# Two blocks of y^T accumulated side by side over x1's own columns and stored untransposed, with one low part of the head moved ahead of statistics

## The chip, the cores and the metric

The kernel runs as one program on all 8 cores of one Trainium2 chip. Each core computes its own 64 of the 512 output columns and reads the whole adjacency matrix. The metric is the device time of the slowest core, in microseconds, as the median of several runs.

## The reference

N is 2048 nodes and D is 512 features. With h(x) = relu(layernorm(x)):

```python
h = jnp.maximum(_layernorm(x), 0.0)
x = x + (adj @ (h @ weight) + bias)                 # layer 0; computed as (adj @ h) @ weight
h = jnp.maximum(_layernorm(x), 0.0)
S = (adj + adj.T) * 0.5 + eye;  d = where(sum(S, 1) > 0, sum(S, 1) ** -0.5, 0)
x = x + (adj @ (d[:, None] * S * d[None, :])) @ h   # layer 1; Coefficient2 is adj itself
```

Layer 1 is evaluated from the right: g = d * h, then z = d * (S g), then y = adj z, and the output is x1 + y, where x1 is what layer 0 left.

## The kernel before, in words

**Tiles.** A row tile has 128 nodes (16 tiles, `NT`), a block has 512 nodes (4 blocks, `NB`), and a group is two row tiles (8 groups, `NG`). `adj_t` holds the transposed adjacency by block and group, 512 KB for each of the 32 pairs (block, group).

**Head.** SyncE's queue loads x by tiles (0 to 3) and then by pairs of tiles (`HEAD`, L31), among loads of adjacency groups. VectorE takes the layernorm statistics (`bn_stats` L655, `bn_aggr` L661), ScalarE the root, the centered tile and the high part `h_hi` (L541), and VectorE the low parts: `h_lo` for each tile (`split_h`, L695) and `a_lo` for each group (`split_a`, L651). TensorE first runs `WARM_UP` = 32 small matmuls on the identity (L437 and L438), then the two tiles of group 0 in plain fp32 (L388), then the steps of layer 0 in three fp32r products each (L373 to L375). The step of group 1 needs `h_lo` of tile 2 (and 3 later), the step of group 2 that of tile 4. On VectorE the order is: low part of group 1, statistics of tile 4, low part of tile 2, statistics of tile 5, low part of tile 3, then `bn_aggr` of tiles 4 and 5.

**Middle.** For each block layer 0 makes t = h^T adj^T in four PSUM banks and multiplies it by the weight (`times_w`). Between its steps VectorE adds adj and adj^T for S, and TensorE sums z^T = g^T S (`add_z`, L429). VectorE also makes `fold` (L858), two identities stacked, in a spare part of `xb`.

**End.** The last `add_z` calls fill two banks with z^T. ScalarE copies each to SBUF (L629), TensorE turns it (`turn_z`, L460), and VectorE scales it into `z_own` (L904), from which `z_ready` counts two halves. Then `last` (L477, matmul L485) computes y^T of one block at a time: for each group it runs two matmuls with a stationary of 64 columns, the even tile of the group into partitions 0 to 63 of a bank and the odd tile into partitions 64 to 127, so that a block's sum lies in two halves. The order is the list `LAST` (L49). The last block is done in two column halves. When a block is done, ScalarE copies the bank to SBUF (L633), TensorE multiplies it by `fold` (`turn_y`, L491, L460), which adds the halves and turns them at once, VectorE adds x1's own columns (L911), and SyncE stores the part (L353). There are five parts (`Y_PARTS`, L52): three blocks and two halves of the last one. The waits of each engine are counts on semaphores (`y_done`, `y_copied`, `y_turned`, `y_ready`).

**Loads of the end.** `LOADED` (L54) is the order in which SyncE loads the 25 groups of adjacency that `last` uses and that no step left in SBUF. Their places follow from their number in this order, and some wait until a step of layer 0 has used what lay there.

Of the kernel before, what the change touches and what calls it, by code (L numbers as in the profile page):

```python
# [5 lines left out]
FP32 = mybir.dt.float32  # L6
FP32R = mybir.dt.float32r
ALU = mybir.AluOpType
# [15 lines left out]
RAWS, TRS, SUMS = 3, 3, 9  # L24
WARM_UP = 32
EPS = 1e-5
# [15 lines left out]
for _t in SYM_ORDER:  # L42
# [5 lines left out]
FIRST_GROUPS, OTHER_GROUPS = (0, 1, 4, 5), (2, 3, 6, 7)  # L48
LAST = [(b, g) for gs in (FIRST_GROUPS, OTHER_GROUPS) for b in range(2) for g in gs] + \  # L49
    [(b, g) for b in (2, 3) for g in range(NG)]  # L50

Y_PARTS = [(0, 0, BT), (1, 0, BT), (2, 0, BT), (3, 0, 2), (3, 2, BT)]  # L52

# [3 lines left out]
def build_program():  # L57
    nc = bass.Bass("TRN2", target_bir_lowering=False)
    x = nc.dram_tensor("x", [N, D], FP32, kind="ExternalInput").ap()
    adj_t = nc.dram_tensor("adj_t", [NB, NG, P, GK * BW], FP32, kind="ExternalInput").ap()  # L60
# [3 lines left out]
    bias = nc.dram_tensor("bias", [1, D], FP32, kind="ExternalInput").ap()  # L64
    out = nc.dram_tensor("out", [NB, P, BT, OWN], FP32, kind="ExternalOutput").ap()

    x_tiles = x.rearrange("(t p) d -> t p d", p=P)
    x_pairs = x.rearrange("(g k p) d -> g p k d", k=GK, p=P)
    w_tiles = weight.rearrange("(c p) d -> c p d", p=P)
# [43 lines left out]


    fold = xb[:, 0, 3 * OWN:4 * OWN]

    h_raw = sum_raw[:, 4:6, :].rearrange("p h (t d) -> p (h t) d", d=D)
    h_plain = sum_raw[:, 8, :].rearrange("p (t d) -> p t d", d=D)
    w_raw = sum_raw[:, 6:8, :].rearrange("p h (c d) -> p (h c) d", d=D)
    result = late[:, LATE_RES, :].rearrange("p (b t n) -> p b t n", b=NB, n=OWN)  # L120

# [5 lines left out]
    with nc.psum_tensor("acc", [P, 8, 512], FP32) as acc, nc.Block() as block:  # L127
# [3 lines left out]
        Z_BANK, Z_TURN_BANK = 4, 6  # L131
        Y_BANK, TURN_BANK = (0, 1, 2, 3), (4, 5, 6, 7)

# [31 lines left out]
        z_turned, z_ready = sem("z_turned"), sem("z_ready")  # L165
        y_done, y_copied, y_turned, y_ready = sem("y_done"), sem("y_copied"), sem("y_turned"), sem("y_ready")

# [33 lines left out]

        def late_slot(u):

            b, g = LAST[u]
            if b == NB - 1 and g > 0:
                view, of, fills = raw_slot(NG * b + g)
                return view, of, 16 * fills
            u = LOADED.index((b, g))
            if u < 5:
                view = late[:, (10, 3, 11, 4, 12)[u], :]  # L210
            elif u < 7:
                view = late[:, 5 + NG * (u - 5), :]
            elif u < 11:
                view = tr_raw[:, u - 7, :] if u < 10 else late[:, 2, :]
            elif u < 15:
                view = late[:, 6 + (u - 11) // 2 + (u - 11) % 2 * NG, :]
            elif u < 19:
                view = late[:, LATE_A + u - 15, :]
            else:
                view = late[:, LATE_T + u - 19, :]  # L220
            return view, late_in[u], 16

        @block.sync
        def _(sp):
# [23 lines left out]
            def load_late(u):  # L248
                b, g = LOADED[u]
                view, of, _ = late_slot(LAST.index((b, g)))  # L250
                sp.dma_start(view, adj_t[b, g, :, :]).then_inc(of, 16)

            def load_x_tile(t, landed):
                sp.dma_start(xb[:, t, :], x_tiles[t, :, :]).then_inc(landed, 16)  # L254

# [11 lines left out]
            for i, (c0, c1) in enumerate(HEAD):  # L267
                if i < 3:
                    continue
                sp.dma_start(xb[:, c0:c1, :], x_pairs[c0 // 2, :, :, :]).then_inc(x_in[i], 16)  # L270
                load_group(i - 1)
                for c in W_LOADS.get(i, ()):
                    sp.dma_start(w_raw[:, c, :], w_tiles[c, :, :]).then_inc(w_in[c], 16)
# [75 lines left out]
            for u in range(19, len(LOADED)):  # L349
                load_late(u)  # L350
            for i, (b, t0, t1) in enumerate(Y_PARTS):
                sp.wait_ge(y_ready, i + 1)
                sp.dma_start(out[b, :, t0:t1, :], result[:, b, t0:t1, :]).then_inc(out_done, 16)  # L353
            sp.wait_ge(out_done, 16 * len(Y_PARTS))

# [15 lines left out]
        def _(pe):  # L371
# [81 lines left out]

            def turn(to, of, by, ready, blocks=range(BT)):


                n = by.shape[1]
                for i in blocks:
                    for half in range(0, P, OWN):
                        ins = nc.tensor.matmul(acc[half:half + OWN, to, i * n:(i + 1) * n],  # L460
                                               of[:, i, half:half + OWN], by, start=True, stop=True)
                ins.then_inc(ready, 1)

            def turn_z(m):
                pe.wait_ge(z_copied, m + 1)
                turn(Z_TURN_BANK + m, uppers[:, NB - 1, :, m * P:(m + 1) * P], identity, z_turned)

# [8 lines left out]

            def last(u, cols, to):  # L477
                b, g = LAST[u]
                pe.wait_ge(z_ready, 1 + (g in OTHER_GROUPS))
                view, of, landed = late_slot(u)  # L480
                pe.wait_ge(of, landed)
                if g == 0:
                    pe.wait_ge(x1_ready, NT - BT + b + 1)
                for k in range(GK):
                    ins = nc.tensor.matmul(acc[OWN * k:OWN * (k + 1), to, cols], z_own[:, GK * g + k, :],  # L485
                                           view[:, k * BW + cols.start:k * BW + cols.stop],
                                           start=g == 0, stop=g == NG - 1)
                if g == NG - 1:
                    ins.then_inc(y_done, 1)

            def turn_y(b):  # L491
                pe.wait_ge(y_copied, b + 1)
                if b == 2:
                    pe.wait_ge(z_ready, 1)
                turn(TURN_BANK[b], uppers[:, b, :, 0:P], fold, y_turned)

            whole, n = slice(0, BW), len(LAST) - NG
            for u in range(n):
                if u == 2:
                    turn_z(1)  # L500
                last(u, whole, Y_BANK[LAST[u][0]])
                if LAST[u] == (1, NG - 1):
                    turn_y(0)
                if LAST[u] == (2, 2):
                    turn_y(1)

            for h in range(2):
                if h:
                    pe.wait_ge(y_copied, 1)
                for g in range(NG):  # L510
                    last(n + g, slice(h * BW // 2, (h + 1) * BW // 2), Y_BANK[h - 1])
                    if g == 4 and h == 0:
                        turn_y(2)
                    if g == 4 and h == 1:
                        pe.wait_ge(y_copied, NB)
                        pe.wait_ge(z_ready, 2)
                        turn(TURN_BANK[NB - 1], uppers[:, NB - 1, :, 0:P], fold, y_turned, (0, 1))
            pe.wait_ge(y_copied, NB + 1)
            pe.wait_ge(y_ready, 1)
            turn(TURN_BANK[0], uppers[:, NB - 1, :, 0:P], fold, y_turned, (2, 3))  # L520

        @block.scalar
        def _(act):
# [103 lines left out]
            for m in range(2):  # L627
                act.wait_ge(z_bank_done, m + 1)
                nc.scalar.copy(uppers[:, NB - 1, :, m * P:(m + 1) * P],  # L629
                               acc[:, Z_BANK + m, :].rearrange("p (t m) -> p t m", m=P)).then_inc(z_copied, 1)  # L630
            for i, (b, t0, t1) in enumerate(Y_PARTS):
                act.wait_ge(y_done, i + 1)
                nc.scalar.copy(uppers[:, b, t0:t1, 0:P],  # L633
                               acc[:, Y_BANK[b if t0 == 0 else 0], t0 * P:t1 * P].rearrange("p (t m) -> p t m", m=P))\
                  .then_inc(y_copied, 1)

        @block.vector
        def _(dve):
            steps = [0]

            def noted(ins):
                steps[0] += 1
                ins.then_inc(chain, 1)
                return steps[0]
# [101 lines left out]
            end_rstd(2)  # L746
            split_a(1)
            dve.wait_ge(x_in[3], 16)
            bn_stats(4)
            split_h(2)  # L750
            bn = bn_stats(5)
            split_h(3)
            end_stats(3, bn)
# [76 lines left out]
            for b in range(1, NB):  # L830
                n, t = NG * b, BT * b
                if b == 1:
# [24 lines left out]
                    make_g(1, 0, BT, aggregated)  # L857
                    noted(nc.vector.tensor_tensor(fold, identity[:, 0:OWN], identity[:, OWN:P], ALU.add))  # L858
                    split_a(n + 4)
# [47 lines left out]

            for i, (b, t0, t1) in enumerate(Y_PARTS):
                y = acc[:, TURN_BANK[b if t0 == 0 else 0], t0 * OWN:t1 * OWN].rearrange("p (t n) -> p t n", n=OWN)
                dve.wait_ge(y_turned, i + 1)  # L910
                nc.vector.tensor_tensor(result[:, b, t0:t1, :], y, own_x[:, BT * b + t0:BT * b + t1, :], ALU.add)\  # L911
                  .then_inc(y_ready, 1)

    return nc
# [17 lines left out]
```

## Time and profile before

| | us |
|---|---|
| median of 3 runs | 295.29 |
| lowest and highest of them | 295.29 and 337.31 |
| the profiled execution's own time | 296.07 |
| its span on the slowest core, 7 | 294.4 |
| spans of the other cores | 292.4 to 293.1 |
| TensorE matmuls busy in that span | 286.0 |

The span runs from the first to the last instruction of a core, and the time of an execution holds some 1.7 us more than the longest span. All timeline numbers are microseconds from the start of core 7's span, unless another core is named. An fp32 matmul of the source appears as two instructions in the trace, so 8 calls are "x16". A number in brackets at the end of a row is idle time of the engine ahead of it, with the engine or transfer that ended it.

### The profile page before, as it was taken

To read this page: it belongs to the slowest core of one execution; us is meant where nothing else is said; L and a number is where in the kernel's file an instruction comes from. 1 tells how busy PE (TensorE), PEld (TensorE's weight loads), DVE (VectorE), ACT (ScalarE), POOL (GpSimd) and SP (SyncE) were. 2 spreads that over 40 slices of the span, in tenths; PEclk is the share of its full clock that TensorE was granted. 3 is DMA by queue.
4 is the path that set the end of the run, shared out by engine and by line. 5 is a ranking of instruction groups with operands and counts; after the bars stand their busy time and mean duration, and the time that the engine had idled before them with its cause. 6 is when DMAs were issued, how large, how long until landed. Compare 5 with 4: busy or idle time off the path is not lost.

```text
span 294.4 us, 4345 instructions; the slowest of 8 cores (292.4 to 294.4 us)
## 1 busy us (share of the span) xinstructions
PE 286.0 (97%) x1400; PEld 207.0 (70%) x1400; DVE 163.9 (56%) x358; ACT 74.0 (25%) x112; POOL 15.8 (5%) x18
## 2 busy tenths in 40 slices
PE   7789999999999999999999999999999999999995
PEld 6357888888885876888668588888588887343453
DVE  3489999799773445678212827776416656310100
ACT  3577885500111113201202114011111220100101
POOL 0000000000005100000005000000015000000000
PEclk9999999999999999999999999999999999999999
DMA  5959999999653996780359889418999999990001
GB/s 116 348 164 304 304 347 328 342 332 293 200 194 142 299 336 200 252 321 27 120 165 286 311 233 317 160 40 285 302 326 324 368 319 320 343 324 9 20 18 38
DMA packets 23158, 69.76 MB, mean 237 GB/s; under 512 B 2272, under 2 KB 5472, under 8 KB 23136
## 3 DMA queue, kind: packets, MB, share of 16 engines
q1 hardware_dynamic: 23136, 69.48, 73.2%
q8 instruction: 12, 0.20, 0.3%
q14 instruction: 10, 0.08, 0.1%
HBM read 68.94 MB, written 0.52 MB: 236 GB/s over the span
## 4 chain that ended last, share of the span: by engine, by line
PE 91%; DMA 3%; DVE 2%; issue 2%; ACT 1%; SPq 1%; DVEq 0%; ACTq 0%
PE acc L373 24%; PE acc L374 23%; PE acc L375 23%; PE acc L429 10%; PE acc L485 9%; DMA xb<-x 3%; PE acc L460 1%; DVE stats L655 1%; ACT h_hi L541 0%; SPq L254 0%; DVE h_lo L695 0%; DVE mv L661 0%; ACT rt L570 0%; SPq L258 0%; ACT xb L633 0%
## 5 line engine op out<-in xcount | busy, mean ns | idle before, releaser
L373 PE MATMUL acc<-a_hi,h_hi 128*128 128x512 f32 x248 | 97.2, 392 | 1.6 <-DVE h_lo L695 1.6
L374 PE MATMUL acc<-a_lo,h_hi 128*128 128x512 f32 x248 | 96.5, 389 | 0.0
L375 PE MATMUL acc<-a_hi,h_lo 128*128 128x512 f32 x248 | 96.5, 389 | 0.0
L373 PEld LDWEIGHTS acc<-a_hi,h_hi 128*128 128x128 f32 x248 | 46.5, 188 | 16.4 <-issue 6.9
L651 DVE TENSOR_TENSOR a_lo<-a_raw,a_hi 128x1024 fp32r<-128x1024 f32 x27 | 33.9, 1256 | 38.7 <-ACT a_hi L529 38.6
L375 PEld LDWEIGHTS acc<-a_hi,h_lo 128*128 128x128 f32 x248 | 46.6, 188 | 9.8
L374 PEld LDWEIGHTS acc<-a_lo,h_hi 128*128 128x128 f32 x248 | 46.6, 188 | 9.3
L529 ACT CAST a_hi<-a_raw 128x1024 fp32r<-128x1024 f32 x27 | 28.3, 1051 | 83.5 <-PE acc L375 78.3
L727 DVE SCALAR_TENSOR_TENSOR sum_raw<-sum_raw,tr_raw 128x1024 f32<-128x1024 f32 x27 | 32.4, 1222 | 4.4 <-DMA tr_raw<-adj_t_rows 3.1
L429 PE MATMUL acc<-sum_raw,xb 128*64 128x512 f32 x108 | 27.4, 597 | 0.0
L367 POOL TENSOR_TENSOR xb<-xb,bias_sb 128x512 f32<-128x512 f32 x12 | 15.1, 1289 | 207.8 <-DVE a_lo L651 207.8
L373 PE MATMUL acc<-w_hi,t_hi 128*128 128x512 f32 x64 | 24.9, 389 | 0.0
L374 PE MATMUL acc<-w_lo,t_hi 128*128 128x512 f32 x64 | 24.9, 389 | 0.0
L375 PE MATMUL acc<-w_hi,t_lo 128*128 128x512 f32 x64 | 24.9, 389 | 0.0
L485 PE MATMUL acc<-late,xb 128*64 128x512 f32 (+1 forms) x124 | 23.9, 523 | 0.0
L429 PEld LDWEIGHTS acc<-sum_raw,xb 128*64 128x64 f32 x108 | 8.0, 136 | 15.8 <-issue 15.8
L485 PEld LDWEIGHTS acc<-late,xb 128*64 128x64 f32 x124 | 8.6, 137 | 11.8 <-issue 10.8
L911 DVE TENSOR_TENSOR late<-acc,xb 128x256 f32<-128x256 f32 (+1 forms) x5 | 1.9, 372 | 26.3 <-PE acc L460 26.3
L774 DVE TENSOR_TENSOR t_lo<-acc,t_hi 128x512 fp32r<-128x512 f32 x16 | 11.1, 691 | 9.7 <-ACT t_hi L552 9.6
L373 PEld LDWEIGHTS acc<-w_hi,t_hi 128*128 128x128 f32 x64 | 12.0, 188 | 2.5
L375 PEld LDWEIGHTS acc<-w_hi,t_lo 128*128 128x128 f32 x64 | 12.0, 188 | 2.5
L374 PEld LDWEIGHTS acc<-w_lo,t_hi 128*128 128x128 f32 x64 | 12.0, 188 | 2.5
(76 smaller groups left out, 193.6 us busy)
## 6 DMA issues: line engine op xcount, KB each, us to landing
tr_raw<-adj_t_rows SPq DMA_DIRECT2D x31, 512.0 KB, 8.7
a_raw<-adj_t SPq DMA_DIRECT2D x27, 512.0 KB, 6.5
sum_raw<-adj SPq DMA_DIRECT2D x27, 512.0 KB, 9.9
late<-adj_t SPq DMA_DIRECT2D x26, 512.0 KB, 11.8
xb<-x SPq DMA_DIRECT2D x6, 512.0 KB, 8.6
xb<-adj SPq DMA_DIRECT2D x5, 512.0 KB, 8.6
tr_raw<-adj_t SPq DMA_DIRECT2D x3, 512.0 KB, 8.2
xb<-x SPq DMA_DIRECT2D x4, 256.0 KB, 5.1
```

Of the source, the lines that this page charges most:

```text
L367: nc.gpsimd.tensor_tensor(xb[:, t, :], xb[:, t, :], bias_sb[:, :], ALU.add)\
L373: nc.tensor.matmul(dst, wh, mh, start=first, stop=False)
L374: nc.tensor.matmul(dst, wh, ml, start=False, stop=False)
L375: return nc.tensor.matmul(dst, wl, mh, start=False, stop=last)
L429: ins = nc.tensor.matmul(dst, g_own[:, t, :], mov, start=t == 0, stop=t == NT - 1)
L460: ins = nc.tensor.matmul(acc[half:half + OWN, to, i * n:(i + 1) * n], of[:, i, half:half + OWN], by, start=True, stop=True)
L485: ins = nc.tensor.matmul(acc[OWN * k:OWN * (k + 1), to, cols], z_own[:, GK * g + k, :], view[:, k * BW + cols.start:k * BW + cols.stop], s ...
L529: nc.scalar.copy(a_hi[:, s % 2, :], view).then_inc(a_hi_ready, 1)
L651: nc.vector.tensor_tensor(a_lo[:, s % 2, :], raw_slot(s)[0], a_hi[:, s % 2, :].bitcast(FP32), ALU.subtract).then_inc(a_lo_ready, 1)
L655: return noted(nc.vector.bn_stats(stats[:, t % 2, :], xb[:, t, :]))
L727: nc.vector.scalar_tensor_tensor(both, both, 1.0, sum_half(t, h, view), ALU.mult, ALU.add, accum_out=rowsum[:, t, h:h + 1])\
L774: nc.vector.tensor_tensor(t_lo[:, c, :], acc[:, bank(b, c), :], t_hi[:, c, :].bitcast(FP32), ALU.subtract)\
```

## The change

Four things change together.

1. **y^T of two blocks side by side.** For each tile of z the matmul for block 2p writes partitions 0 to 63 and the matmul for block 2p+1 writes partitions 64 to 127, with the same stationary. Each half of the partitions sums all 16 tiles itself. Blocks 0 and 1 are one part of 512 columns; blocks 2 and 3 are two parts of 256 columns, in banks of their own. `LAST` is reordered to match, and `LOADED` with it.
2. **x1 inside the accumulation.** Ahead of each part, matmuls with x1's own columns as the stationary and the identity as the moving operand open the sum. `fold`, the turns of y, the additions on VectorE and their semaphores go. ScalarE copies the finished bank straight into `result`, and the store waits on that copy. The output tensor is transposed on the host side of the launch.
3. **Layout of x.** The input is laid out by pairs of tiles, so a pair's load has 4 KB in a row per partition where it had two pieces of 2 KB. The tile loads read 2 KB pieces at a 4 KB step.
4. **Head.** VectorE makes the low part of tile 2 ahead of the statistics of tile 4, and that of tile 3 ahead of those of tile 5. `WARM_UP` is 28 instead of 32.

```diff
-WARM_UP = 32
+WARM_UP = 28
-LAST = [(b, g) for gs in (FIRST_GROUPS, OTHER_GROUPS) for b in range(2) for g in gs] + \
-    [(b, g) for b in (2, 3) for g in range(NG)]
-Y_PARTS = [(0, 0, BT), (1, 0, BT), (2, 0, BT), (3, 0, 2), (3, 2, BT)]
+LAST = [(b, g) for g in FIRST_GROUPS + OTHER_GROUPS for b in (0, 1)] + [(b, g) for g in range(NG) for b in (2, 3)]
+Y_PARTS = [(0, 0, BW, 0), (1, 0, BW // 2, 1), (1, BW // 2, BW, 2)]
...
-                sp.dma_start(xb[:, t, :], ...)
+                sp.dma_start(xb[:, t, :], x[t // GK, :, t % GK * D:(t % GK + 1) * D]).then_inc(landed, 16)
...
-                sp.dma_start(xb[:, c0:c1, :], x_pairs[c0 // 2, :, :, :]).then_inc(x_in[i], 16)
+                sp.dma_start(xb[:, c0:c1, :].rearrange("p k d -> p (k d)"), x[c0 // GK, :, :]).then_inc(x_in[i], 16)
...
-                sp.dma_start(out[b, :, t0:t1, :], result[:, b, t0:t1, :]).then_inc(out_done, 16)
+                sp.dma_start(out[pair, :, c0:c1], result[:, pair, c0:c1]).then_inc(out_done, 16)
...
+            def begin_y(i):
+                pair, c0, c1, to = Y_PARTS[i]
+                pe.wait_ge(x1_ready, NT - BT + to + 1)
+                for t in range(c0 // P, c1 // P):
+                    for part in range(2):
+                        nc.tensor.matmul(acc[OWN * part:OWN * (part + 1), to, t * P:(t + 1) * P],
+                                         own_x[:, (2 * pair + part) * BT + t, :], identity, start=t == c0 // P, stop=False)
+            def last(i, g):
+                pair, c0, c1, to = Y_PARTS[i]
+                pe.wait_ge(z_ready, 1 + (g in OTHER_GROUPS))
+                slots = [late_slot(2 * pair + part, g) for part in range(2)]
+                for _, of, landed in slots:
+                    pe.wait_ge(of, landed)
                 for k in range(GK):
+                    for part in range(2):
+                        ins = nc.tensor.matmul(acc[OWN * part:OWN * (part + 1), to, c0:c1], z_own[:, GK * g + k, :],
+                                               slots[part][0][:, k * BW + c0:k * BW + c1],
+                                               start=False, stop=k == GK - 1 and g == NG - 1)
+                return ins
+            begin_y(0)
+            for n, g in enumerate(FIRST_GROUPS + OTHER_GROUPS):
+                if n == 1:
                     turn_z(1)
+                ins = last(0, g)
+            ins.then_inc(y_done, 1)
+            for i in (1, 2):
+                begin_y(i)
                 for g in range(NG):
+                    ins = last(i, g)
+                ins.then_inc(y_done, 1)
...
-                nc.scalar.copy(uppers[:, b, t0:t1, 0:P], acc[:, Y_BANK[...], ...]).then_inc(y_copied, 1)
+                nc.scalar.copy(result[:, pair, c0:c1], acc[:, of, c0:c1]).then_inc(y_ready, 1)
...
+            split_h(2)
             dve.wait_ge(x_in[3], 16)
             bn_stats(4)
-            split_h(2)
+            split_h(3)
             bn = bn_stats(5)
-            split_h(3)
             end_stats(3, bn)
...
-                    noted(nc.vector.tensor_tensor(fold, identity[:, 0:OWN], identity[:, OWN:P], ALU.add))
...
-                nc.vector.tensor_tensor(result[:, b, t0:t1, :], y, own_x[:, BT * b + t0:BT * b + t1, :], ALU.add)\
-                  .then_inc(y_ready, 1)
```

## Rows read from the trace of the kernel before

**Rows 1.** The page: span, busy time of TensorE, traffic in 40 slices.

```profile
span 294.4 us, 4345 instructions; the slowest of 8 cores (292.4 to 294.4 us)
...
PE 286.0 (97%) x1400; PEld 207.0 (70%) x1400; DVE 163.9 (56%) x358; ACT 74.0 (25%) x112; POOL 15.8 (5%) x18
...
GB/s 116 348 164 304 304 347 328 342 332 293 200 194 142 299 336 200 252 321 27 120 165 286 311 233 317 160 40 285 302 326 324 368 319 320 343 324 9 20 18 38
```

**Rows 2.** Who waited for whom, TensorE: total, times, longest us.

```profile
PE acc L373 <- DVE h_lo L695: 1.6, 2, 1.3
```

**Rows 3.** The chain that ended last, end of the span: start, us, what.

```profile
259.23 1.72 PE acc L429 x8
...
262.66 0.87 PE acc L460 x16
263.53 12.02 PE acc L485 x56
275.55 0.47 PE acc L460 x16
...
289.66 1.32 PE acc L485 x12
...
291.06 0.38 ACT xb L633
...
291.68 0.47 PE acc L460 x8
...
292.24 0.29 DVE late L911
```

**Rows 4.** The timeline at the end: the stores' issues, and z's first half.

```profile
259.34 0.69 DVE L904 TENSOR_TENSOR xb<-acc,half_dinv 128x512 f32<-128x512 f32 x1 [5.43 <-PE acc L460]
...
276.63 16.31 SPq L353 DMA_DIRECT2D out<-late  x5
```

**Rows 5.** DMA issues by line: count, KB each, median us to landing.

```profile
out<-late SPq DMA_DIRECT2D x3, 128.0 KB, 1.7
...
out<-late SPq DMA_DIRECT2D x2, 64.0 KB, 1.6
```

**Rows 6.** The timeline of the head, VectorE.

```profile
11.82 0.69 DVE L655 BATCH_NORM_STATS2 stats<-xb 128x6 f32<-128x512 f32 x1 [1.96 <-DMA xb<-x]
12.62 0.25 DVE L661 BATCH_NORM_AGGREGATE mv<-stats 128x2 f32<-128x6 f32 x2
...
16.14 0.69 DVE L655 BATCH_NORM_STATS2 stats<-xb 128x6 f32<-128x512 f32 x1
...
16.74 0.73 DVE L695 SCALAR_TENSOR_TENSOR h_lo<-sum_raw,rstd,h_hi 128x512 fp32r<-128x512 f32 x1
...
17.39 0.68 DVE L655 BATCH_NORM_STATS2 stats<-xb 128x6 f32<-128x512 f32 x1
...
18.00 0.73 DVE L695 SCALAR_TENSOR_TENSOR h_lo<-sum_raw,rstd,h_hi 128x512 fp32r<-128x512 f32 x1
...
18.65 0.24 DVE L661 BATCH_NORM_AGGREGATE mv<-stats 128x2 f32<-128x6 f32 x2
```

**Rows 7.** The timeline of the head, TensorE.

```profile
1.90 5.20 PE L438 MATMUL acc<-identity 128*64 128x64 f32 x64 [1.90 <-POOL identity L360]
8.49 3.67 PE L388 MATMUL acc<-a_raw,sum_raw 128*128 128x512 f32 x8 [1.38 <-DMA a_raw<-adj_t]
...
17.62 0.47 PE L373 MATMUL acc<-a_hi,h_hi 128*128 128x512 f32 x1 [1.32 <-DVE h_lo L695]
...
23.60 0.47 PE L373 MATMUL acc<-a_hi,h_hi 128*128 128x512 f32 x1 [0.29 <-DVE h_lo L695]
```

**Rows 8.** The same timeline on core 2: the warm-up.

```profile
1.90 6.50 PE L438 MATMUL acc<-identity 128*64 128x64 f32 x64 [1.90 <-POOL identity L360]
```

**Rows 9.** DMA issues of the head: x by pairs and a group's load.

```profile
a_raw<-adj_t SPq DMA_DIRECT2D x27, 512.0 KB, 6.5
...
xb<-x SPq DMA_DIRECT2D x6, 512.0 KB, 8.6
```

More of the change, by code:

```diff
@@ L58, in build_program @@
     nc = bass.Bass("TRN2", target_bir_lowering=False)
-    x = nc.dram_tensor("x", [N, D], FP32, kind="ExternalInput").ap()
+    x = nc.dram_tensor("x", [NT // GK, P, GK * D], FP32, kind="ExternalInput").ap()
     adj_t = nc.dram_tensor("adj_t", [NB, NG, P, GK * BW], FP32, kind="ExternalInput").ap()
@@ L64, in build_program @@
     bias = nc.dram_tensor("bias", [1, D], FP32, kind="ExternalInput").ap()
-    out = nc.dram_tensor("out", [NB, P, BT, OWN], FP32, kind="ExternalOutput").ap()
-    x_tiles = x.rearrange("(t p) d -> t p d", p=P)
-    x_pairs = x.rearrange("(g k p) d -> g p k d", k=GK, p=P)
+    out = nc.dram_tensor("out", [NB // 2, P, BW], FP32, kind="ExternalOutput").ap()
     w_tiles = weight.rearrange("(c p) d -> c p d", p=P)
@@ L112, in build_program @@
     assert at <= nc.sbuf_usable_end, at
-    fold = xb[:, 0, 3 * OWN:4 * OWN]
     h_raw = sum_raw[:, 4:6, :].rearrange("p h (t d) -> p (h t) d", d=D)
@@ L119, in build_program @@
     w_raw = sum_raw[:, 6:8, :].rearrange("p h (c d) -> p (h c) d", d=D)
-    result = late[:, LATE_RES, :].rearrange("p (b t n) -> p b t n", b=NB, n=OWN)
+    result = late[:, LATE_RES, :].rearrange("p (b i) -> p b i", i=BW)
     own_x, g_own, z_own = (xb[:, :, i * OWN:(i + 1) * OWN] for i in range(3))
@@ L131, in build_program @@
         Z_BANK, Z_TURN_BANK = 4, 6
-        Y_BANK, TURN_BANK = (0, 1, 2, 3), (4, 5, 6, 7)
         def bank(b, c):
@@ L165, in build_program @@
         z_turned, z_ready = sem("z_turned"), sem("z_ready")
-        y_done, y_copied, y_turned, y_ready = sem("y_done"), sem("y_copied"), sem("y_turned"), sem("y_ready")
+        y_done, y_ready = sem("y_done"), sem("y_ready")
         def sum_half(t, h, of=None):
@@ L200, in raw_slot, with late_slot @@
             return a_raw[:, s % RAWS, :], raw_in[s % RAWS], s // RAWS + (s % RAWS > 0)
-        def late_slot(u):
-            b, g = LAST[u]
+        def late_slot(b, g):
             if b == NB - 1 and g > 0:
@@ L249, in load_late @@
                 b, g = LOADED[u]
-                view, of, _ = late_slot(LAST.index((b, g)))
+                view, of, _ = late_slot(b, g)
                 sp.dma_start(view, adj_t[b, g, :, :]).then_inc(of, 16)
             def load_x_tile(t, landed):
-                sp.dma_start(xb[:, t, :], x_tiles[t, :, :]).then_inc(landed, 16)
+                sp.dma_start(xb[:, t, :], x[t // GK, :, t % GK * D:(t % GK + 1) * D]).then_inc(landed, 16)
             def load_first(k):
@@ L350, in _ @@
                 load_late(u)
-            for i, (b, t0, t1) in enumerate(Y_PARTS):
+            for i, (pair, c0, c1, _) in enumerate(Y_PARTS):
                 sp.wait_ge(y_ready, i + 1)
-                sp.dma_start(out[b, :, t0:t1, :], result[:, b, t0:t1, :]).then_inc(out_done, 16)
+                sp.dma_start(out[pair, :, c0:c1], result[:, pair, c0:c1]).then_inc(out_done, 16)
             sp.wait_ge(out_done, 16 * len(Y_PARTS))
@@ L452, in _, with turn @@
             add_z_tile(11)
-            def turn(to, of, by, ready, blocks=range(BT)):
-                n = by.shape[1]
-                for i in blocks:
+            def turn(to, of, ready):
+                for i in range(BT):
                     for half in range(0, P, OWN):
-                        ins = nc.tensor.matmul(acc[half:half + OWN, to, i * n:(i + 1) * n],
-                                               of[:, i, half:half + OWN], by, start=True, stop=True)
+                        ins = nc.tensor.matmul(acc[half:half + OWN, to, i * P:(i + 1) * P],
+                                               of[:, i, half:half + OWN], identity, start=True, stop=True)
                 ins.then_inc(ready, 1)
@@ L465, in turn_z @@
                 pe.wait_ge(z_copied, m + 1)
-                turn(Z_TURN_BANK + m, uppers[:, NB - 1, :, m * P:(m + 1) * P], identity, z_turned)
+                turn(Z_TURN_BANK + m, uppers[:, NB - 1, :, m * P:(m + 1) * P], z_turned)
             for t in range(NT - BT, NT):
@@ L475, in _ @@
             add_z(NT - 1, 1).then_inc(z_bank_done, 1)
-            def last(u, cols, to):
-                b, g = LAST[u]
+            def begin_y(i):
[5 more added lines that the diff above has]
+                                         own_x[:, (2 * pair + part) * BT + t, :], identity, start=t == c0 // P, stop=False)
@@ L479, in last @@
+            def last(i, g):
+                pair, c0, c1, to = Y_PARTS[i]
                 pe.wait_ge(z_ready, 1 + (g in OTHER_GROUPS))
[L480 to L483, printed above, removed]
+                slots = [late_slot(2 * pair + part, g) for part in range(2)]
+                for _, of, landed in slots:
+                    pe.wait_ge(of, landed)
                 for k in range(GK):
-                    ins = nc.tensor.matmul(acc[OWN * k:OWN * (k + 1), to, cols], z_own[:, GK * g + k, :],
-                                           view[:, k * BW + cols.start:k * BW + cols.stop],
-                                           start=g == 0, stop=g == NG - 1)
@@ L488, in last @@
[L488 to L499, printed above, removed]
-                    turn_z(1)
[L501 to L505, printed above, removed]
@@ L507, in _ @@
-            for h in range(2):
-                if h:
-                    pe.wait_ge(y_copied, 1)
-                for g in range(NG):
[L511 to L517, printed above, removed]
@@ L518, in _ @@
-            pe.wait_ge(y_copied, NB + 1)
-            pe.wait_ge(y_ready, 1)
-            turn(TURN_BANK[0], uppers[:, NB - 1, :, 0:P], fold, y_turned, (2, 3))
+                    for part in range(2):
+                        ins = nc.tensor.matmul(acc[OWN * part:OWN * (part + 1), to, c0:c1], z_own[:, GK * g + k, :],
+                                               slots[part][0][:, k * BW + c0:k * BW + c1],
+                                               start=False, stop=k == GK - 1 and g == NG - 1)
@@ L630, in _ @@
                                acc[:, Z_BANK + m, :].rearrange("p (t m) -> p t m", m=P)).then_inc(z_copied, 1)
-            for i, (b, t0, t1) in enumerate(Y_PARTS):
+            for i, (pair, c0, c1, of) in enumerate(Y_PARTS):
                 act.wait_ge(y_done, i + 1)
-                nc.scalar.copy(uppers[:, b, t0:t1, 0:P],
-                               acc[:, Y_BANK[b if t0 == 0 else 0], t0 * P:t1 * P].rearrange("p (t m) -> p t m", m=P))\
-                  .then_inc(y_copied, 1)
+                nc.scalar.copy(result[:, pair, c0:c1], acc[:, of, c0:c1]).then_inc(y_ready, 1)
         @block.vector
@@ L906, in _ @@
                   .then_inc(z_ready, 1)
-            for i, (b, t0, t1) in enumerate(Y_PARTS):
-                y = acc[:, TURN_BANK[b if t0 == 0 else 0], t0 * OWN:t1 * OWN].rearrange("p (t n) -> p t n", n=OWN)
-                dve.wait_ge(y_turned, i + 1)
-                nc.vector.tensor_tensor(result[:, b, t0:t1, :], y, own_x[:, BT * b + t0:BT * b + t1, :], ALU.add)\
-                  .then_inc(y_ready, 1)
     return nc
@@ L925 @@
         cols = np.roll(np.arange(D), -OWN * c)
-        ins.append({"x": np.ascontiguousarray(x[:, cols]), "adj_t": adj_t, "adj": adj, "adj_t_rows": adj_t_rows,
+        own = x[:, cols].reshape(NT // GK, GK, P, D).transpose(0, 2, 1, 3)
+        ins.append({"x": np.ascontiguousarray(own).reshape(NT // GK, P, GK * D), "adj_t": adj_t, "adj": adj, "adj_t_rows": adj_t_rows,
                     "weight": np.ascontiguousarray(weight[cols][:, cols]),
@@ L929 @@
     res = run_bass_kernel_spmd(build_program(), ins, core_ids=list(range(CORES)))
-    parts = [r["out"].transpose(0, 2, 1, 3).reshape(N, OWN) for r in res.results]
+    parts = [r["out"].reshape(NB, OWN, BW).transpose(0, 2, 1).reshape(N, OWN) for r in res.results]
     return np.concatenate(parts, axis=1)
```

## The prediction

> **What bounds the kernel now.** I read the page first, then who waited for whom, then the chain that ended last at its end, and then the timelines of both ends. The page shows TensorE busy for 286.0 of 294.4 us on the slowest core [rows 1]. So the reader is to look for the few microseconds outside, and for matmuls that could go. The list of waits has 1.6 us on `h_lo`, in two places of the head [rows 2]; the chain's end has a last turn that waits for ScalarE's copy [rows 3]; the rest of the gaps lies ahead of the first matmuls. From the second of the two `h_lo` waits, at 23.60 [rows 7] to the last turn, the list holds no other wait: every change of that instant shifts all that follows one for one. After the last matmul of y at 290.98 (289.66 + 1.32) comes a serial tail: copy, turn, addition, store [rows 3].
>
> **The streaming matmuls of y: nothing.** Before, each of 32 pairs (block, group) is 2 fp32 calls of 512 columns, 64 in all; after, 16 groups-by-pairs are 4 such calls each, again 64 (the last pair as twice as many of half the length, as the last block is now). The rate is 12.02 / 56 = 0.215 us an instruction [rows 3], two instructions side by side in the halves of the array. The new order still alternates the halves, so I keep the rate. What is new is that the two moving operands come from two tiles of SBUF. Bounds: a loss of the pairing would double part of 27.5 us, a gain I see no source for. I take 0, since the z matmuls already read two different tiles in the two halves, at 1.72 / 8 = 0.215 us too [rows 3].
>
> **x1 in the accumulation against the turns.** Part 0 opens with 4 tiles x 2 halves = 8 calls of 128 columns, which is the shape and number of `turn_z`: 0.87 us for x16 [rows 3]. Parts 1 and 2 have 4 calls each, half of that, 0.44 us. Sum added: 1.74 us. Removed ahead of the last y matmul: three turns of x16 at 0.47 us, and one of x8, half of that (the three look alike) [rows 3], 1.64 us. Net +0.10 us on TensorE, all on the path. It cannot hide: TensorE has no gap there.
>
> **The tail.** Before: last matmul ends 290.98, the copy 291.06 to 291.44, the turn from 291.68, the addition 292.24 to 292.53 [rows 3], the last store's issue ends 292.94 (276.63 + 16.31) [rows 4]. After: the copy of 128x256 stays, and the store follows it. What goes is 292.53 - 291.44 = 1.09 us. The last store is 128 KB where it was 64 KB: 1.7 against 1.6 us to landing [rows 5], +0.1. Net -0.99 us. The only doubt is whether a copy releases SyncE as fast as the addition does; between 0 and +0.1, I take 0.
>
> **Cover at the junction.** The y matmuls wait for the first half of z, ready at 259.34 + 0.69 = 260.03 [rows 4]; `begin_y(0)` runs ahead of them and adds 0.87 us of cover. The second half is wanted after 32 y instructions, 6.9 us, in both orders. The adjacency for a group must now be there for both blocks at once, one load or 0.86 us sooner, and the load of group 7 of block 2 is now the last of 25. The slices of 7.36 us show the traffic falling from 324 to 9 GB/s at about 265 [rows 1], while pair 1 starts at about 276. So 0. Were that cover gone, each late 512 KB would cost up to 1.6 us at 324 GB/s.
>
> **VectorE and ScalarE elsewhere.** `fold` goes from the middle, five additions of 0.29 to 0.42 us and two copies from the end. None is on the path except the last ones, counted above. VectorE does not release TensorE's list in the middle [rows 2], so 0.
>
> **The head, low part first.** The starts are: statistics 16.14, low part 16.74, statistics 17.39, low part 18.00, `bn_aggr` 18.65 [rows 6]. Statistics to low part is 0.60, low part to statistics 0.65, low part to `bn_aggr` 0.65. `bn_aggr` depends on the statistics of tile 5, and where they are directly ahead of it, it starts 12.62 - 11.82 = 0.80 us after they do [rows 6]. New order from 16.14: low part, +0.65 statistics, +0.60 low part, +0.65 statistics, +0.80 `bn_aggr`, at 18.84. So the low part of tile 2 is 0.60 us earlier, and group 1 can start at 17.02 instead of 17.62. But `bn_aggr` is 0.19 us later, and from it runs the chain to `h_lo` of tile 4, for which TensorE waited at 23.60 even with the late start of group 1 [rows 7]. TensorE gets its 0.60 us and waits for 0.29 + 0.60 + 0.19 = 1.08 us there. What is late next is therefore the same wait, and the head costs +0.19 us. Between 0 (if the next wait absorbs the drain) and +0.19, I take +0.19. The statistics of tile 4 did not wait for their x, so nothing is gained by moving the low part ahead of that wait.
>
> **Warm-up.** 4 calls, 8 instructions, less: 8 x 5.20 / 64 = 0.65 us on core 7, where TensorE then waits for adjacency until 8.49 anyway [rows 7]. On core 2 the warm-up seems to run right up to the first real matmul (ending 1.90 + 6.50 = 8.40, against 7.10 on core 7) [rows 7, 8], and there it frees a few tenths, which again end in the wait for tile 4. So 0.
>
> **Layout of x.** Pair loads become rows of 4 KB. A pair took 8.6 us to land where a group with 4 KB rows took 6.5 [rows 9]. The pairs are not waited for on the path, but the queue is shared with tile 3, for which VectorE waited 1.96 us on core 7 alone [rows 6]. Bounds: a gain of 1.96 us there (worth 1.3 us, since the next slowest core has 293.1), a loss of 2.1 us if the now spaced tile loads land as pairs did against groups (8.6 - 6.5). Tile 3 is issued ahead of the pairs and its bytes are the same, so I take 0.
>
> **Sum.** +0.10 - 0.99 + 0.19 = -0.70 us. The profiled execution, 296.07 with span 294.4, would become 295.4 with span 293.7. It is 0.8 us above the median, 295.29, so the forecast is 294.6.
>
> **Rivals.**
> (a) *The tile of x on the slowest core lands on time.* For it: core 7 is the only one to wait 1.96 us and is 1.3 us longer than the next [rows 1, 6]. Against: nothing of the change touches tile 3's place in the queue. 294.6 - 1.3 = 293.3.
> (b) *The gain is given back in the head.* If the spaced tile loads of x land somewhat later, the chain to tile 4 starts later, one for one. A delay of 0.7 us gives 295.3, no change; the bound of 2.1 us gives 296.7, slower.
> (c) *The clock falls in the longer gap.* On core 7 the gap ahead of L388 grows from 1.39 to 2.04 us. The first 8 instructions took 3.67 us at the full clock [rows 7]; at 1.2 GHz they take 7.34, end at 15.83, the next 8 end at 19.50 instead of 16.29, and group 1, which takes up to 23.60 - 0.29 - 17.62 = 5.69 us, ends at 25.19 where group 2 could start at 23.79. That is +1.4 us, 296.0, slower than before; with both sets slow it is +5.1, 299.7. It decides from the point where a 2.0 us gap no longer keeps the clock. Against: the gap of 1.39 us left the following matmuls at full rate [rows 7].
> The Trainium skill, "TensorE: Matmul & The Clock Gate", section "The HAM clock gate", has the reduced clock as the default state that activity lifts and idling brings back, which speaks against cutting the warm-up. By that rule (c) is the outcome wherever the warm-up ends before the clock has risen, by the trace not on core 7.
> (d) *The change doesn't do what it says in the array*: y matmuls with operands from two tiles lose a tenth of their rate, 27.5 x 0.1 = +2.8 us, 297.4. Against: the z matmuls.
>
> **Chances.** Forecast 0.60 (its own range 294.1 to 295.1); (a) 0.12; (b) 0.17; (c) 0.06; (d) 0.02; 0.03 for what I don't see. The range takes in (a), the null form of (b) and the small form of (c), 293.1 to 296.0, and leaves some 0.13 out. A measurement of this kernel can tell about 2%, 5.9 us. No case but large forms of (c) and (d) comes near: faster 0.01, same 0.97, slower 0.02.
>
> **What would show it.** Right: no L460 turn of y, the copy as last compute, the store's issue some 0.2 us behind it; 16 + 8 + 8 instructions for x1 taking 1.74 us; `h_lo` of tile 2 0.6 us earlier against its `a_lo`; a single wait of about 1.1 us at group 2. Wrong: group 2 starting earlier against `a_lo` of group 1 than it does now, where 23.60 - 16.14 = 7.46 us lie between the first operation behind that `a_lo` and group 2 (7.65 by my sum), a gap in the y matmuls, L388 at half rate, or spans that differ by where x lands.

## The result and the profile after

The changed kernel took 295.79 us (median of 20 runs, 295.09 to 296.73), the kernel before 295.25 in as many (295.20 without three in which the cores of one die were slowed and the time was 22 us longer or more; the ratios, and the medians of the experiments, leave such executions out). The ratio is 1.0023, with a 95% interval of 1.0013 to 1.0032. So it is slower by some 0.6 us, where I forecast 0.7 us less. The profiled execution took 295.31, with a span of 293.6 on core 3: 0.8 us under the span of before [rows 1] and against the trend of the runs. That single profile (295.31 with span 293.6, where I had 295.4 with 293.7) would have called the forecast right.

The chain that ended last, end of the span, kernel after, core 3 (start, us, what):

```profile
259.21 1.72 PE acc L421 x8
260.93 0.87 PE acc L474 x16
261.80 1.72 PE acc L486 x8
263.52 0.87 PE acc L451 x16
264.39 12.02 PE acc L486 x56
276.41 0.44 PE acc L474 x8
276.85 6.91 PE acc L486 x64
283.75 0.44 PE acc L474 x8
284.19 6.93 PE acc L486 x64
...
291.20 0.37 ACT late L614
```

The y matmuls keep 12.02 us for x56, as before [rows 3]. The three openings with x1 (L474) take 0.87 + 0.44 + 0.44 = 1.75 us. The copy is the last compute, and from its start to the end of the span there are 293.6 - 291.20 = 2.40 us, where it was 294.4 - 291.06 = 3.34 [rows 1, 3].

The timeline of the head on the same core, VectorE:

```profile
15.94 0.75 DVE L674 SCALAR_TENSOR_TENSOR h_lo<-sum_raw,rstd,h_hi 128x512 fp32r<-128x512 f32 x1
16.61 0.69 DVE L634 BATCH_NORM_STATS2 stats<-xb 128x6 f32<-128x512 f32 x1
17.21 0.73 DVE L674 SCALAR_TENSOR_TENSOR h_lo<-sum_raw,rstd,h_hi 128x512 fp32r<-128x512 f32 x1
17.86 0.69 DVE L634 BATCH_NORM_STATS2 stats<-xb 128x6 f32<-128x512 f32 x1
18.65 0.25 DVE L640 BATCH_NORM_AGGREGATE mv<-stats 128x2 f32<-128x6 f32 x2
```

and TensorE:

```profile
1.90 4.94 PE L430 MATMUL acc<-identity 128*64 128x64 f32 x56 [1.90 <-POOL identity L352]
9.06 7.11 PE L380 MATMUL acc<-a_raw,sum_raw 128*128 128x512 f32 x16 [2.21 <-DMA a_raw<-adj_t]
16.84 0.47 PE L365 MATMUL acc<-a_hi,h_hi 128*128 128x512 f32 x1 [0.67 <-DVE h_lo L674]
...
23.61 0.47 PE L365 MATMUL acc<-a_hi,h_hi 128*128 128x512 f32 x1 [1.07 <-DVE h_lo L674]
```

From the low part of tile 2 to `bn_aggr` there are 2.71 us (15.94 to 18.65), where the same four operations, in the old order, took 2.51 [rows 6]. TensorE waits 1.07 us at group 2 (0.29 before [rows 7]), and from the first operation behind `a_lo` to group 2 it is 7.67 us, against 7.46. What this page can't show stands in the list of spans and clocks that each run leaves: in 17 of the 20 executions some core had a mean granted clock under 0.998 (26 cores of 160, most at 0.994), and in 15 it was the one with the longest span. All cores of the profile stood at 1.000.

### The profile page after: what moved, and what is told of

The parts are those of the page before. It is cut to its first block, busy times and chain, and to the rows that moved or that the text cites. A ratio compares the mean times of both kernels' runs of the same rounds, so it can differ in the third digit from the quotient of the medians.

```text
span 293.6 us, 4291 instructions; the slowest of 8 cores (292.0 to 293.6 us)
## 1 busy us (share of the span) xinstructions
PE 285.2 (97%) x1392; PEld 208.9 (71%) x1392; DVE 162.1 (55%) x352; ACT 72.8 (25%) x110; POOL 15.8 (5%) x18
## 4 chain that ended last, share of the span: by engine, by line
PE 91%; DMA 4%; DVE 1%; SPq 1%; issue 1%; ACT 0%; DVEq 0%; ACTq 0%
PE acc L365 24%; PE acc L366 23%; PE acc L367 23%; PE acc L421 10%; PE acc L486 9%; DMA xb<-x 4%; DVE h_lo L674 1%; PE acc L474 1%; PE acc L451 1%; SPq L246 1%; DVE stats L634 0%; SPq L250 0%; ACT h_hi L522 0%; DVE mv L640 0%; SPq L223 0%
## 5 line engine op out<-in xcount | busy, mean ns | idle before, releaser
L486 PE MATMUL acc<-late,xb 128*64 128x256 f32 (+1 forms) x156 | 26.7, 450 | 0.0
L486 PEld LDWEIGHTS acc<-late,xb 128*64 128x64 f32 x156 | 12.9, 137 | 11.2 <-issue 6.9
L533 ACT CAST t_hi<-acc 128x512 fp32r<-128x512 f32 x16 | 9.4, 587 | 17.6 <-PE acc L367 17.6
```

The source lines that it names most:

```text
L486: ins = nc.tensor.matmul(acc[OWN * part:OWN * (part + 1), to, c0:c1], z_own[:, GK * g + k, :], slots[part][0][:, k * BW + c0:k * BW + c1], ...
L533: nc.scalar.copy(t_hi[:, c, :], acc[:, bank(b, c), :]).then_inc(t_hi_ready, 1)
```

## The experiments

"E" below is the kernel with the new end alone: the diff of this change without its head order, warm-up and x layout. In the table, "low" counts cores under a mean granted clock of 0.998 among all cores of the executions counted. "Span" is the mean over the other cores. "Over" is the median of time minus longest span. Each set of kernels ran on one chip together with the kernel before; the chips of the four sets differ, and the chip of the first row is not on record. The ratios compare with the kernel before of the same set, and are not exactly the quotients of the two medians.

| set, kernel | us | ratio, interval | low | span | over |
|---|---|---|---|---|---|
| changed kernel | 295.79 | 1.0023 (1.0013 to 1.0032) | 26/160 | 292.54 | 2.14 |
| 1 before | 295.06 | | 2/272 | 292.93 | 1.61 |
| 1 e1: E | 294.75 | 1.0000 (0.9982 to 1.0017) | 1/80 | 292.15 | 1.94 |
| 1 e2: changed, warm-up 32 | 295.58 | 1.0018 (1.0005 to 1.0031) | 0/96 | 292.73 | 2.03 |
| 1 e3: changed, old order | 295.88 | 1.0018 (1.0002 to 1.0035) | 18/96 | 292.40 | 1.68 |
| 1 e4: before, warm-up 28 | 295.71 | 1.0019 (1.0000 to 1.0039) | 7/96 | 292.82 | 1.67 |
| 2 before | 295.30 | | 2/264 | 292.96 | 1.62 |
| 2 e5: E + new layout | 295.21 | 0.9993 (0.9981 to 1.0006) | 0/96 | 292.54 | 1.98 |
| 2 e6: E + new order | 295.31 | 0.9999 (0.9985 to 1.0014) | 0/80 | 292.38 | 2.31 |
| 2 e7: E again | 294.85 | 0.9976 (0.9965 to 0.9987) | 0/96 | 292.18 | 2.04 |
| 2 e8: E, warm-up 24 | 295.65 | 1.0012 (0.9995 to 1.0029) | 30/80 | 292.04 | 1.56 |

**e1, the new end alone**, against the changed kernel. This diff and some below are shortened.

```diff
-WARM_UP = 28
+WARM_UP = 32
-            split_h(2); bn_stats(4); split_h(3); bn_stats(5)
+            bn_stats(4); split_h(2); bn_stats(5); split_h(3)
-    x = ("x", [NT // GK, P, GK * D])
+    x = ("x", [N, D]), with the loads of before
```

> Only the new end (y^T of two blocks side by side, no turn, new output); head order, 32 warm-up calls and x layout as in the kernel before. Theory A (the end gains, the head gives it back through a clock that falls more often after a shorter warm-up): -0.8 us against before, 294.4, and about as few cores with a mean clock below 1.000 as the kernel before has. Rival B (something in the end is itself slower in the runs without a profile): no gain or +0.5 us.

The span fell by 0.78 us, as I had worked out (0.89 without the head). The median time fell by 0.31 us only, the ratio is 1.0000, and its interval holds 1. The rest is in "over", to which I come with e13.

**e2, the changed kernel with 32 warm-up calls.**

```diff
-WARM_UP = 28
+WARM_UP = 32
```

> The changed kernel with 32 warm-up calls again. Theory A: the time falls by about 1 us from the changed kernel's 295.8 to 294.7, and most of the cores at clock 0.994 are gone. Rival C (the layout of x or the new order of the head costs it, the 0.994 lies elsewhere): stays at 295.8 with as many cores at 0.994.

All low cores went, as theory A had it; the time fell by 0.2 us and not by 1. So the clock is one cost of several: the mean span is 0.58 us over that of E. The 28 calls had one good side: the cores that were not low had a span 0.1 to 0.2 us shorter with the shorter warm-up (292.54 in the changed kernel against 292.73 here; 292.82 in e4 against 292.93; 292.04 in e8 against 292.18 in e7).

**e3, the changed kernel with the old order in the head.**

```diff
-            split_h(2); bn_stats(4); split_h(3); bn_stats(5)
+            bn_stats(4); split_h(2); bn_stats(5); split_h(3)
```

> The changed kernel with the low parts of tiles 2 and 3 behind the statistics as before. Theory A: group 2 starts 0.19 us earlier against a_lo of group 1, the time falls by 0.2 us at most, cores at 0.994 as often as in the changed kernel. Rival D (the 1.1 us wait ahead of group 2 lets the clock fall): the 0.994 go and the time falls by about 1 us.

The low cores stayed (18 of 96), so the longer wait ahead of group 2 does not cause them: rival D falls. Its profile caught one, core 6. The timeline of TensorE:

```profile
1.90 5.40 PE L430 MATMUL acc<-identity 128*64 128x64 f32 x56 [1.90 <-POOL identity L352]
9.34 8.80 PE L380 MATMUL acc<-a_raw,sum_raw 128*128 128x512 f32 x16 [2.04 <-DMA a_raw<-adj_t]
```

and the same core by stretches (the value behind POOL's is the granted clock):

```profile
4.00:8.00 4.00, 3.30 (x39) 3.16 (x37) 2.42 (x11) 2.26 (x5) 0.00 (x0) 1.00 0.82 125
8.00:12.00 4.00, 2.66 (x4) 1.19 (x5) 2.24 (x8) 1.29 (x4) 0.00 (x0) 0.70 1.00 369
12.00:16.00 4.00, 4.00 (x9) 1.75 (x9) 2.94 (x7) 3.85 (x6) 0.00 (x0) 0.87 0.79 290
```

The warm-up ends at 7.30, adjacency lands at 9.34, and L380 takes 8.80 us where it takes 7.11 at the full clock: +1.69. The granted clock is 0.70 and 0.87 in the two stretches, a time at 1.2 GHz among time at 2.4.

The profiles of all kernels, core by core, show what the warm-up has to do with it. Nine cores fell in the head, all after a gap of 1.84 to 3.69 us between the warm-up and the first matmuls on adjacency; eight others kept the clock after gaps of 1.93 to 2.50 us. A gap of 1.84 us or more was met by 4 cores of 8 with 24 calls, by 8 of 32 with 28, and by 3 of 88 with 32.

**e4, the kernel before with 28 warm-up calls.**

```diff
-WARM_UP = 32
+WARM_UP = 28
```

> The kernel before with 28 warm-up calls and nothing else. Theory A: +1 us against before, 296.2, most executions with a core at 0.994. Rival C or D: no change, 295.25, few cores below 1.000.

Six of 12 executions had a low core, the slowest each time. Those took 296.66, the other six 294.99. The shorter warm-up alone costs 0.65 us in the median, with an interval of the ratio that begins at 1.0000. Theory A's size of 1 us was too large, and half of the executions had a low core where it expected most; its sign and kind were right.

**e5 and e6, the new layout alone and the new order alone on top of E.** They are the parts of e1's diff, one left in each.

> The new end with the new layout of x alone beside it (32 warm-up calls, old head order). Theory E (the 4 KB rows of the pairs take the queue from tiles 2 and 3 of x and the two first halves of adjacency): VectorE's statistics of tile 2 or 3 and the first L388 matmuls wait longer on transfers, mean span of the undisturbed cores 0.3 to 0.4 us above the 292.15 of the end alone, time +0.4. Rival F (the layout does nothing, the new order costs all): mean span 292.15.

> The new end with the new head order alone beside it (32 warm-up calls, old layout of x). Theory: mean span of the undisturbed cores +0.19 us, 292.35, and the wait ahead of group 2 is 1.05 us. Rival F: +0.58 us, 292.73, as in the changed kernel with 32 warm-up calls.

Layout +0.36 to 0.39 us and order +0.20 to 0.23 in the mean span (against e7 and e1); together 292.75, and e2, which has both, has 292.73. Both expectations held.

**e7, E once more.** The kernel is e1's.

> The new end alone once more, against the kernel before on the same chip as the others of this call. Theory A: mean span of the undisturbed cores 0.8 us under that of the kernel before, time -0.3 to -0.8 us. Rival B (the gain in the span is not a gain in the time): mean span -0.8, time within 0.1.

Span -0.78 again, time -0.45, here clear of no change.

**e8, E with 24 warm-up calls.**

```diff
-WARM_UP = 32
+WARM_UP = 24
```

> The new end with 24 warm-up calls, old order and layout. Theory A (a longer gap ahead of the first matmuls on adjacency, the clock falls in it): more cores below 0.998 than with 28 calls, over 2 of 8 in each execution, time 1 to 1.7 us above the end alone. Rival G (what matters is not the gap but the layout of x): about as many as with 32 calls, 0 or 1 core in 12 executions.

30 low cores of 80, in every execution, and 0.8 us over e7. Part of the 0.8 is hidden by a smaller "over" (1.56 against 2.04). The worst core of its profile, core 0, timeline of TensorE:

```profile
1.90 4.48 PE L432 MATMUL acc<-identity 128*64 128x64 f32 x48 [1.90 <-POOL identity L354]
10.06 9.77 PE L382 MATMUL acc<-a_raw,sum_raw 128*128 128x512 f32 x16 [3.69 <-DMA a_raw<-adj_t]
```

The number of warm-up calls decides first: 0 or 1 low core with 32 calls in e1, e2, e5, e6 and e7, 7 of 96 to 26 of 160 with 28, 30 of 80 with 24. The new layout or the new order without the shorter warm-up have none (e5, e6, e2), and the shorter warm-up without them has 30 (e8) and 7 (e4). So theory A holds, and rivals C and G fall as the cause. But the layout seems to add to it: e3 and e4 ran on one chip with 28 calls, their heads differ in the layout alone, and e3 had 18 low cores where e4 had 7 (the changed kernel had 26 of 160).

**e9 to e12, which half of the layout, and a longer warm-up.** On this chip the cores of one die lost clock in the middle of the kernel too (core 7 of e12 at 31.6 us, for one), and did so in the kernel before as well (93 low cores of 272). So I compare the mean spans of the other die (cores 0 to 3, no low core in any kernel).

| set 3 | us | span, cores 0 to 3 | over |
|---|---|---|---|
| before | 295.81 | 292.92 | 1.63 |
| e9: E, wide rows for pairs 4 to 15 | 295.81 | 292.19 | 1.75 |
| e10: E, tiles 0 to 3 at a 4 KB step | 296.14 | 292.58 | 1.84 |
| e11: E, warm-up 36 | 295.00 | 292.11 | 1.56 |
| e12: E | 295.26 | 292.12 | 2.22 |

```diff
 e9, order of x's rows in memory, rows from 4 * P on:
-        own[4 * P:] as it is, loaded as two pieces of 2 KB
+        own[4 * P:].reshape(NT // GK - 2, GK, P, D).transpose(0, 2, 1, 3), loaded as one row of 4 KB
 e10: the same for own[:4 * P], whose tiles are then loaded at a 4 KB step; the pairs as before
 e11: WARM_UP = 36
```

> The new end, 32 warm-up calls, old head order; x with 4 KB rows for the pairs of tiles 4 to 15 only, tiles 0 to 3 contiguous as before. Theory E1 (the pairs' wide rows take their share of the transfer engines ahead of tiles 2 and 3): mean span of the undisturbed cores 292.5, as with the whole new layout. Rival E2 (the tile loads at a 4 KB step are slower themselves): 292.15.

> The same with the layouts swapped: tiles 0 to 3 at a 4 KB step, pairs of two 2 KB pieces as before. Theory E1: 292.15. Rival E2: 292.5.

> The new end with 36 warm-up calls. If the clock alone decides, no core below 0.998 and the time of the end alone, 294.8. If the warm-up is in the way of the first matmuls on cores whose clock rises late, up to 0.4 us of it reaches group 1 and most of it goes into the wait at group 2: mean span +0.0 to +0.2.

> The new end alone as the measure for the other three of this call: mean span 292.15, time 294.8, which is 0.3 to 0.5 us under the kernel before.

The wide rows cost 0.07 us, which is within the noise of these means (standard errors of 0.05 to 0.07 us), the tiles at a 4 KB step 0.46: rival E2 holds, E1 falls. The timelines of VectorE for core 3 show where. With E (e12):

```profile
4.16 0.69 DVE L636 BATCH_NORM_STATS2 stats<-xb 128x6 f32<-128x512 f32 x1 [2.93 <-DMA xb<-x]
...
5.73 0.69 DVE L636 BATCH_NORM_STATS2 stats<-xb 128x6 f32<-128x512 f32 x1
...
9.75 1.51 DVE L636 BATCH_NORM_STATS2 stats<-xb 128x6 f32<-128x512 f32 x2 [0.68 <-DMA xb<-x]
```

and with spaced tiles (e10):

```profile
10.20 1.40 DVE L636 BATCH_NORM_STATS2 stats<-xb 128x6 f32<-128x512 f32 x2 [1.40 <-DMA xb<-x]
```

The statistics of tiles 2 and 3 wait 1.40 us for x instead of 0.68. The other cores agree: in the mean of eight, the statistics of tile 2 start at 9.26 to 9.29 us in e1, e7, e9 and e12, at 9.65 in e5 and at 9.86 in e10. Why spaced rows land later was not tried. The longer warm-up changed neither span nor low cores on this chip, but "over" fell from 2.22 to 1.56.

**e13 to e16, what lies beyond the span.** The kernel before has 1.57 to 1.67 us over its longest span in each of its executions in the four sets; E (e1, e7, e12) and the changed kernel have 1.56 to 2.6. The traces of nearly all of them have a transfer on the instruction queue after 291 us. Transfers of 292 to 298, kernel after, core 3 (queue, kind: packets, MB, share):

```profile
q1 hardware_dynamic: 144, 0.13, 6.4%
q8 instruction: 1, 0.02, 1.3%
```

The kernel before starts its last one at 287 to 290 us on all eight cores and has none later. The changed kernel has it late on 5 cores, e5, e6, e7 and e12 on all 8, e4 nowhere, and e11 on all 8 but ahead of 291.

Landing times tie the two together more closely. Take the latest landing on any core, each core's transfers being counted from the start of its own span. In seven profiles (the changed kernel, e1, e3, e5, e6, e7 and e10) it lies 0.49 us above the execution's own time, to 0.01 us: 295.80 against 295.31 in the changed kernel, 295.10 against 294.61 in e1, 297.14 against 296.65 in e10. In these the execution ends with the fetch, whatever its longest span. In e2, e8, e9 and e12 a transfer is late too, but lands at most 2.03 us behind the longest span, and "over" stays at 1.53 to 1.71. So a late fetch costs nothing as long as it lands within 2.0 us of the end of the longest span; from 2.2 us on it set the time.

e13, e14 and e15 put small matmuls behind the last y matmul, where TensorE only waits:

```diff
+            for _ in range(12):        # 4 in e15
+                nc.tensor.matmul(acc[0:OWN, RING[-1], 0:OWN], identity[:, 0:OWN], identity[:, 0:OWN],
+                                 start=True, stop=True)
```

> The new end alone (32 warm-up calls, old head order and layout) with 12 small matmuls on the identity behind the last y matmul, into a bank nobody reads, while TensorE waits for the others. Theory H (the last 16 KB of TensorE's instructions are fetched only after the span, and the program waits for them): the fetch moves ahead of the end of the span on all cores, the time over the longest span falls from 1.9 to 2.2 us to 1.6 in nearly all executions, the time falls by 0.4 to 0.5 us to 294.3, and the kernel is 0.25% faster than the one before. Rival I (the excess is skew between cores or the store's landing): it stays between 1.6 and 2.6, time 294.8.

> The changed kernel with the same 12 matmuls behind its last y matmul. Theory H: the time over the longest span 1.6 in nearly all executions (2.14 without), time 0.3 to 0.5 us lower than the changed kernel's, that is 295.3 to 295.5, still not under the kernel before, since clock and head remain. Rival I: 295.8.

> As the first of this call with 4 small matmuls (16 instructions) in place of 12. Theory H: 16 instructions, as many as 36 instead of 32 warm-up calls added, are enough: the fetch is ahead of 291 us on all cores, excess 1.6, time 294.3. Rival I: 294.8.

> The kernel before with 30 warm-up calls. With 32 its last fetch of TensorE's instructions starts at 288, with 28 there is none. Theory H: with 30 either none, or one so late that the excess over the longest span grows beyond 1.7 us and the time by up to 0.5. Rival I: excess 1.6, time 295.1 but for cores whose clock falls.

| set 4 | us | ratio, interval | low | span | over |
|---|---|---|---|---|---|
| before | 295.65 | | 1/240 | 293.38 | 1.63 |
| e13: E, 12 behind | 294.79 | 0.9971 (0.9958 to 0.9983) | 0/64 | 292.63 | 1.57 |
| e14: changed, 12 behind | 296.10 | 1.0014 (1.0000 to 1.0028) | 18/96 | 293.05 | 1.64 |
| e15: E, 4 behind | 295.00 | 0.9976 (0.9960 to 0.9992) | 2/88 | 292.54 | 1.52 |
| e16: before, warm-up 30 | 295.54 | 1.0007 (0.9990 to 1.0024) | 5/96 | 293.27 | 1.62 |

"Over" is 1.49 to 1.59 in every execution of e13 and e15, and 1.49 to 1.68 in e14. In their profiles the instruction transfer lies ahead of 291 on all cores, but for core 3 of e14, whose y matmuls end 2 us later. Theory H holds, rival I falls. The median times in us missed my numbers, as this chip ran all kernels 0.4 to 0.5 us longer in the span. e14, with 18 low cores, shows no clear gain over the changed kernel (ratios 1.0014 and 1.0023, with intervals that overlap). e16 brought no late fetch. That the instructions are TensorE's I infer: only their number was changed in e11, e13 and e15.

The Trainium skill, "Runtime: NRT & Kernel Launch", section "Instruction fetch mechanics", has the instructions refilled in blocks of 16 KB by the sequencer's own queue, at a cost that is mostly hidden. The trace agrees on the size (0.02 MB a packet) and, up to the last matmul, on the cost: TensorE's list of waits in the changed kernel has three entries, all in the head. At the end the runs show 0.3 to 0.6 us that nothing hides (medians of "over" in E and the changed kernel against 1.6).

e13 has the lowest ratio here, 0.86 us under the kernel before in the median, and its tail runs where TensorE only waits. The intervals of e7, e11 and e15 overlap with its own, and E without a tail did not run on that chip, so how much of the 0.86 the tail brings is shown in "over" and not in the time.

## Why the prediction was wrong

Three terms failed: the warm-up and the layout of x, both put at 0, and the time beyond the span, taken as fixed. The end itself came out nearly as forecast.

- *Streaming y matmuls, 0*: right, 12.02 us for x56.
- *x1 against the turns, +0.10*: right. 1.75 us against the 1.74 I had; the openings are all on the path.
- *Tail, -0.99*: right inside the span, -0.94 in the two profiles. The span of E is 0.78 us shorter, where end and openings gave 0.89.
- *Head order, +0.19*: right, +0.20 to 0.23, with the wait at group 2 of 1.07 us for the 1.08 forecast.
- *Layout of x, 0*: wrong. "Tile 3 is issued ahead of the pairs and its bytes are the same, so I take 0": the bytes are, the step between rows is not, and it costs 0.4 us. The bound on that side had been written down (rival (b)), and no row of before spoke for its middle.
- *Warm-up, 0*: wrong, the largest miss. I argued from the order of arrival, that TensorE waits for adjacency anyway. Rival (c) had the mechanism, and its place, and a price of 1.4 us on a core that is hit; low cores are 1.3 us longer than the others here. What failed is its chance, 0.06: I judged it by core 7 of one execution, where the gap was 1.39 us. The slowest of eight cores sets the time, so a fall that hits one core in six (26 of 160) hits 17 executions of 20. The Trainium skill, "TensorE: Matmul & The Clock Gate", section "The HAM clock gate", which I had set beside (c), has idling bring the reduced clock back. The runs agree: the nine cores that fell in the head did so after 1.84 to 3.69 us without a matmul.
- *Sum against span, then time*: the step "The profiled execution, 296.07 with span 294.4, would become 295.4 with span 293.7" took the 1.7 us around the span as fixed. It is not: a late fetch of instructions adds 0.5 us in the median (2.14 against 1.6). That the change leaves TensorE's program to end near a block's edge is my inference. No rival had this.

In sum, by the measured parts: -0.8 (end, the span of E) + 0.2 (order) + 0.4 (layout) + 0.65 (clock) + 0.5 (fetch) = +0.95 us; measured +0.54. The costs do not add fully. For the fetch the profiles show it, as it costs nothing where the longest span has grown (e12, with a span of 296.5 us and 1.63 over it); for the head it stands to reason, as a delay counts only on the core that ends last, but was not shown. How the four share the 0.4 us was not told apart.

## What to carry to other kernels

A cost that falls on one core at random is to be priced for the slowest of eight, and its chance read from all cores of many executions and not from one profile. Waiting time at the start is not free to shorten when the work in it keeps the clock. A gain within the span is no gain in the time until the time beyond the span is looked at: here a few idle instructions behind the last matmul brought that time from medians of 1.9 to 2.2 us down to 1.5 to 1.6.

## What the runs showed of the hardware

- With 56 warm-up instructions and a gap of 2.04 us ahead of the first matmuls on adjacency, one core's clock fell (0.70 over 8 to 12 us, L380 8.80 us); after a gap of 2.21 us another's did not (7.11 us). In all profiles, nine cores fell after gaps of 1.84 to 3.69 us and eight held after 1.93 to 2.50. So the length of the gap alone does not decide.
- The same 256 KB of a tile, in rows of 2 KB, land later when the rows are 4 KB apart: 0.46 us in the mean span of 4 cores on one chip (e10 against e12), and 0.36 with the whole new layout in that of 8 cores on another (e5 against e7).
- The 16 KB instruction transfer can start behind a core's last instruction (at 294.56 us on core 3 of the changed kernel, whose span is 293.6), and in seven profiles the execution ended with it. 4 calls more of small matmuls, in the warm-up (e11) or behind the last y matmul (e15), moved it ahead of 291 us.
